# Attention block on eight cores: a second home for probs, head 15's scores ahead of head 14's transposes, and token transposes ahead of the modulation columns

## The chip, the cores and the metric

The kernel runs on all eight NeuronCores of one Trainium2 chip as one program. The cores exchange nothing: cores 0 to 3 work on the first batch element, cores 4 to 7 on the second, and each of the four owns a quarter of the queries. The time is the device time of the slowest core, in microseconds (us); every comparison here is of that time.

## The reference, cut to what matters

Two batches of 1024 tokens with 256 channels pass an adaLN block. From a condition c come six rows (shift, gain and gate for attention and for the feed-forward part); the attention has 16 heads of 128 channels, rotary positions and a causal mask; the feed-forward part is a base matrix plus a shared and six routed low-rank experts, of which two are chosen per token.

```
mod = silu(c) @ wmod                      # sa, ca, ga, sb, cb, gb
h = layernorm(x) * (1 + ca) + sa
q, k, v = h @ Wq + bq, h @ Wk + bk, h @ Wv + bv
q, k = rotary(q * scale), rotary(k)
attn = softmax(mask(q @ k.T))             # per head
x = x + ga * ((attn @ v) @ Wo + bo)
h = layernorm(x) * (1 + cb) + sb
x = x + gb * (h @ W_base + b_base + shared(h) + top2_experts(h))
```

Everything is float32. Where the kernel multiplies large operands it splits each into a high and a low part (names ending in _hi and _lo, type fp32r) and adds three passes: high x high, low x high, high x low.

## The kernel before, in words

The kernel is written by hand, engine by engine: each of the five instruction streams (SP for most DMAs, TensorE, ScalarE, VectorE, GpSimd, called POOL) is a fixed list, and semaphores alone order the engines against each other. An instruction that waits holds up everything behind it on its engine. The order of the lists is what the change touches.

**Head of the program.** SP issues the loads in the order tokens 0 and 1, wmod, tokens 2 and 3, identity, then the weights of Wk and Wq and the tables (lines 293 to 310). TensorE waits for a constant, runs WARM_UP = 5 matmuls on ones (keep_warm, line 367; each call shows as two matmuls in the profile, so five calls are x10), then waits for silu(c) and wmod and forms the shift and gain columns (modulation_columns, line 382; 16 matmuls of one column), waits for the identity and transposes the four token tiles of the first group (turn_tokens, line 393; 8 transposes), runs WARM_WAIT = 2 matmuls on ones, transposes the second group (8), and goes on with the keys and queries of head 0. Meanwhile VectorE takes the statistics of the tokens (L895, L898), takes over the columns (take_columns, L929), forms reciprocal and shift of the layernorm (scale_and_shift, L903 and L905), normalises some of the tiles (L910), and then makes the low parts of the tokens (tokens_rest_of, L917, and tokens_lo, L924) and rotates the first keys (L962). ScalarE's list in that stretch is: root of the first group, normalise tiles 0 and 1, split_hi of Wk (L689, which needs the DMA of wk_raw), root of the second group (L673), tokens_hi of the first group (L696, which needs the columns and the transposes), normalise tile 7, split_hi of Wq, tokens_hi of the second group.

**Loop over heads.** TensorE's list runs two heads ahead with keys and queries. For head h it issues the scores (score, line 451: the second tile of 128 queries has 1024 keys and six matmuls, the first has 512 keys and three), then keys and queries of head h + 2, the three groups of transposes of the probabilities (turn_probs, line 468), and, in odd heads, the gather of the pair (gather, line 493: probabilities times tokens, 48 matmuls), and in the heads after it values (line 511) and project (line 529) of the pair before. VectorE takes the row maximum of a score tile and writes the masked scores to probs (maximum, L951), ScalarE makes the exponential in place (exponential, L716) and splits off the high part of the turned probabilities (probs_hi, L730); VectorE makes the low part (probs_lo, L976). Since the last keys of the first tile fit into the empty corner of the second, merge_tiles copies three blocks across (L724 on ScalarE, L984 on VectorE). POOL adds the swapped halves of the rotary keys (L260) and makes their low part (L265). probs has one home of 1536 columns, so maximum(h) waits for the last transposes of h - 1 (t_ready).

PSUM: two banks called turned receive the transposes, three banks called work rotate over keys, queries, values, projections and gathers in the order that work_order lists (its semaphores are work_ready and work_freed). The last transposes of head 14 go to a work bank ("t2") and not to turned.

**Handover at the end.** The scores of head 14 stand inside the gather of heads 12 and 13. Then TensorE's list is: turn_probs(14, 0), turn_probs(14, 1), score(15, 1), turn_probs(14, 2), score(15, 0), values(12), values(13), turn_probs(15, 0), project(12), turn_probs(15, 1), project(13), turn_probs(15, 2), gather of heads 14 and 15. turn_probs(15, 0) waits for the exponential of head 15's second tile and for a count (pt_lo) that VectorE raises by hand once probs_lo(14, 2) and probs_lo(14, 1) are through:

```
if i == 0:
    pe.wait_ge(exp_done, nth(h, 1))
    if h >= 1:
        pe.wait_ge(pt_lo, turn_count(h - 1, 2))
```

Of the kernel before, what the change touches and what calls it, by code (L numbers as in the profile page):

```python
# [12 lines left out]
P = 128  # L13
# [7 lines left out]
WARM_UP, WARM_WAIT, WARM_ON = 5, 2, 4  # L21
# [32 lines left out]
def work_order():  # L54

    uses = []
    for h in STEPS:
        pair_done = h >= 2
        if h % 2 == 0:
            uses += [("k0", h + 2)] + [("o", h - 2)] * pair_done + [("q", h + 2), ("k1", h + 2)] + [("o", h - 1)] * pair_done  # L60
        else:
            uses += [("y", h - 3)] * pair_done + [("k0", h + 2), ("q", h + 2)]
            if h in GATE_HEADS:
                uses += [("gate", GATE_HEADS.index(h))]
            uses += [("y", h - 2)] * pair_done + [("k1", h + 2)]
            if h >= 0:
                uses += [("g0", h // 2), ("g1", h // 2)]
    h = HEADS
    uses += [("t2", h - 2), ("o", h - 4), ("o", h - 3), ("y", h - 4), ("y", h - 3), ("g0", h // 2 - 1), ("g1", h // 2 - 1)]
    uses += [("o", h - 2), ("o", h - 1), ("bias", 0), ("y", h - 2), ("y", h - 1)]  # L70
    return {use: n for n, use in enumerate(uses)}


def build(nc, dram, out):
    with ExitStack() as ctx:
# [27 lines left out]
        probs = sb("probs", [P, sum(TILE_KEYS)])  # L103
# [30 lines left out]
        wmod = [probs[:, 0:KC * CH].rearrange("p (k n) -> p k n", k=KC), wmod_late[:, 0], wmod_late[:, 1]]  # L134
# [91 lines left out]
        def prob_tile(t):  # L226
            return probs[:, PROB_AT[t]:PROB_AT[t] + TILE_KEYS[t]]
# [42 lines left out]
        def _(sp):  # L270
# [23 lines left out]
            load_tokens(1)  # L294
            load_modulation(0)
            load_tokens(2)
            load_tokens(3)
            sp.dma_start(ident[:, :], dram["ident"]).then_inc(ident_in, 16)
# [67 lines left out]
        def _(pe):  # L366
# [26 lines left out]
            def turn_tokens(g):  # L393

                for i in range(GT * g, GT * (g + 1)):
                    pe.wait_ge(*normalised[i])
                    for k in range(KC):
                        mm = nc.tensor.transpose(hT_ps[KC * g + k][:, i % GT * P:(i % GT + 1) * P],
                                                 x_sb[:, i, k * P:(k + 1) * P], ident[:, :])
                        if i % GT == GT - 1:  # L400
                            mm.then_inc(hT_ready, 1)
# [66 lines left out]
            def turn_probs(h, i):  # L468
# [17 lines left out]
                for n, (t, j) in enumerate(TURNS[i]):  # L486
                    at = PROB_AT[t] + j * P
                    mm = nc.tensor.transpose(out_ps[:, n * P:(n + 1) * P], probs[:, at:at + P], ident[:, :])  # L488
                    if n == 0 and (h, i) == (HEADS - 2, 2):
                        mm.then_inc(work_ready, 1)  # L490
# [178 lines left out]
        def _(act):  # L669
# [42 lines left out]
            def exponential(h, t):  # L712
# [3 lines left out]
                nc.scalar.activation(prob_tile(t), prob_tile(t), ACT.Exp, bias=neg_max[:, h % 2, t:t + 1], scale=-1.0,  # L716
                                     accum_out=row_sum[:, h % 2, t:t + 1]).then_inc(exp_done, 1)

            def merge_tiles(h):

                act.wait_ge(exp_done, QT * (h + 1))
                for g in range(MERGED):
                    rows = slice(g * OWN_IN_BLOCK, (g + 1) * OWN_IN_BLOCK)
                    last = nc.scalar.activation(prob_tile(1)[rows, (JB - MERGED + g) * P:N],  # L724
                                                prob_tile(0)[rows, g * P:MERGED * P], ACT.Copy)
                last.then_inc(merged, 1)
# [49 lines left out]
            for h in STEPS:  # L776
# [47 lines left out]
                elif h >= 1:  # L824
# [66 lines left out]
        def _(dve):  # L891
# [54 lines left out]
            def maximum(h, t):  # L946

                dve.wait_ge(s_ready, nth(h, t))
                if h >= 1:
                    dve.wait_ge(t_ready, turn_count(h - 1, 2))  # L950
                nc.vector.tensor_tensor_reduce(out=prob_tile(t), in0=scores[t][:, :],  # L951
# [27 lines left out]
            def merge_tiles(h):  # L979

                dve.wait_ge(exp_done, QT * (h + 1))
                for g in range(MERGED):
                    rows = slice(g * OWN_IN_BLOCK, (g + 1) * OWN_IN_BLOCK)
                    last = nc.vector.tensor_reduce(prob_tile(1)[rows, (JB - MERGED + g) * P:N],  # L984
                                                   prob_tile(0)[rows, g * P:MERGED * P].unsqueeze(2), AX.X, ALU.max)
# [166 lines left out]
            merge_tiles(h + 1)  # L1152
            values_lo(h - 1)
# [244 lines left out]
```

## Time and profile before

| what | us |
|---|---|
| median of three runs (lowest, highest) | 239.22 (238.09, 240.81) |
| profiled execution | 238.28 |
| its span on the slowest core (4) | 236.5 |
| spans of the eight cores | 232.9 to 236.5 |
| TensorE busy on core 4 | 218.9 (93%) |
| VectorE, ScalarE, POOL busy | 171.7, 144.9, 151.2 |

The profile is of one execution, and its rows are of core 4 unless another core is named. Times in rows are microseconds from the start of that core's span. A row of the timeline has the start, the length, the engine (PE is TensorE, PEld its weight loads, DVE is VectorE, ACT ScalarE, SPq the queue of SP), the line of the program, the operation, what it writes and reads with its shape, how many instructions were merged into the row (x), and in brackets the idle time of the engine before it with what ended that. Matmul ends are modelled. PEclk, the granted clock, is 1.00 at 2.4 GHz and 0.50 at 1.2 GHz.

### The profile page before, as it was taken

What the parts mean: (1) busy time and instruction counts of PE and PEld (TensorE: products, weight loads), DVE (VectorE), ACT (ScalarE), POOL (GpSimd) and SP (SyncE); (2) the same over time, 40 slices, a digit from 0 to 9 for tenths busy, and PEclk for the clock granted to TensorE, in tenths of its full rate; (3) what the DMA queues carried; (4) which work ended last, traced back from release to release, by engine and by line L of the source; (5) the groups of instructions that cost most, each with busy time, mean ns of one, the idle gap of its engine ahead of it and who ended that gap; (6) DMA issues with size and microseconds to landing.
All of it is one profiled execution on the core that took longest, in us unless ns stands there. A gap on an engine that the chain in (4) does not pass through costs nothing.

```text
span 236.5 us, 4040 instructions; the slowest of 8 cores (232.9 to 236.5 us)
## 1 busy us (share of the span) xinstructions
PE 218.9 (93%) x1292; PEld 189.8 (80%) x1292; DVE 171.7 (73%) x348; ACT 144.9 (61%) x307; POOL 151.2 (64%) x140
## 2 busy tenths in 40 slices
PE   6598988899999999999999899999999999979983
PEld 4576866698889888988897778987998897869871
DVE  2588878956797679667957788588848885792673
ACT  5365886945874588358816874587458545762450
POOL 2040384769980999199927998699469826887000
PEclk9679999999999999999999999999999999999999
DMA  6983376746454426443582252415311521110001
GB/s 143 303 279 100 80 156 176 158 99 147 105 155 104 124 69 153 112 92 71 102 242 80 55 145 69 133 44 157 69 44 46 155 69 46 44 47 0 3 1 44
DMA packets 22901, 24.98 MB, mean 106 GB/s; under 512 B 3952, under 2 KB 17760, under 8 KB 22880
## 3 DMA queue, kind: packets, MB, share of 16 engines
q1 hardware_dynamic: 22736, 24.72, 41.3%
q8 instruction: 11, 0.18, 0.4%
q14 instruction: 10, 0.08, 0.2%
q10 hardware_dynamic: 144, 0.00, 0.0%
HBM read 13.96 MB, written 0.26 MB: 60 GB/s over the span
## 4 chain that ended last, share of the span: by engine, by line
PE 69%; DVE 8%; ACT 6%; POOL 6%; issue 4%; DMA 4%; SPq 1%; DVEq 0%; ACTq 0%; POOLq 0%
PE work L506 22%; PE work L433 15%; PE scores L464 11%; PE turned L488 5%; PE work L535 5%; PE work L524 4%; DMA probs<-in_L_wmod 3%; ACT probs L716 2%; POOL turn L260 2%; POOL kT_lo L265 2%; PE work L446 2%; DVE turn L962 2%; PE work L388 1%; ACT kT_hi L737 1%; DMA swapped<-turn 1%
## 5 line engine op out<-in xcount | busy, mean ns | idle before, releaser
L265 POOL TENSOR_TENSOR kT_lo<-turn,kT_hi 128x512 fp32r<-128x512 f32 x30 | 38.5, 1296 | 38.9 <-ACT kT_hi L737 38.5
L260 POOL TENSOR_TENSOR turn<-turn,swapped 128x512 f32<-128x512 f32 x31 | 39.7, 1291 | 10.4 <-DMA swapped<-turn 10.3
L962 DVE SCALAR_TENSOR_TENSOR turn<-work,bk_t,rot_k 128x1024 f32<-128x1024 f32 x32 | 40.9, 1279 | 2.2 <-PE work L433 2.2
L506 PE MATMUL work<-pT_hi,h_tok_lo 128*128 128x512 f32 (+7 forms) x128 | 40.4, 315 | 0.0
L506 PE MATMUL work<-pT_hi,h_tok_hi 128*128 128x512 f32 (+7 forms) x128 | 40.3, 315 | 0.0
L506 PE MATMUL work<-pT_lo,h_tok_hi 128*128 128x512 f32 (+7 forms) x128 | 40.3, 315 | 0.0
L716 ACT ACTIVATE probs<-probs,neg_max 128x512 f32<-128x512 f32 (+1 forms) x32 | 29.8, 933 | 12.6 <-DVE neg_max L951 12.6
L951 DVE CUSTOM_DVE_ANT_0 probs<-scores,mask_t 128x512 f32<-128x512 f32 (+1 forms) x32 | 29.6, 954 | 9.2 <-PE scores L464 8.5
L976 DVE TENSOR_TENSOR pT_lo<-turned,pT_hi 128x384 fp32r<-128x384 f32 x47 | 25.7, 551 | 6.3 <-ACT pT_hi L730 6.3
L730 ACT ACTIVATE pT_hi<-turned 128x384 fp32r<-128x384 f32 x47 | 22.9, 490 | 9.0 <-PE turned L488 8.7
L488 PE MATMUL turned<-ident_t,probs 128*128 128x128 f32 x141 | 23.6, 279 | 3.7 <-DVE pT_lo L976 1.5
L506 PEld LDWEIGHTS work<-pT_hi,h_tok_hi 128*128 128x128 f32 x128 | 24.2, 189 | 1.4 <-issue 0.2
L506 PEld LDWEIGHTS work<-pT_lo,h_tok_hi 128*128 128x128 f32 x128 | 24.3, 189 | 1.1
L506 PEld LDWEIGHTS work<-pT_hi,h_tok_lo 128*128 128x128 f32 x128 | 24.2, 189 | 1.0
L737 ACT ACTIVATE kT_hi<-turn 128x512 fp32r<-128x512 f32 x32 | 19.9, 626 | 6.6 <-POOL turn L260 6.4
L990 DVE TENSOR_TENSOR gT_lo<-work,gT_hi 128x512 fp32r<-128x512 f32 x15 | 10.3, 690 | 18.1 <-ACT gT_hi L747 18.0
L488 PEld LDWEIGHTS turned<-ident_t,probs 128*128 128x128 f32 x141 | 16.0, 140 | 8.5 <-ACT probs L716 4.5
L433 PE MATMUL work<-hT_hi,wk_hi 128*128 128x512 f32 x64 | 20.7, 405 | 0.0
L464 PE MATMUL scores<-kT_hi,qT_hi 128*128 128x512 f32 x48 | 20.4, 425 | 0.3 <-ACT h_tok_lo L709 0.3
L433 PE MATMUL work<-hT_lo,wk_hi 128*128 128x512 f32 x64 | 20.1, 393 | 0.6 <-DVE hT_lo L924 0.6
L433 PE MATMUL work<-hT_hi,wk_lo 128*128 128x512 f32 x64 | 19.9, 392 | 0.0
L743 ACT ACTIVATE qT_hi<-turn_q 128x256 fp32r<-128x256 f32 x16 | 6.7, 416 | 21.6 <-DVE turn_q L1004 21.6
(172 smaller groups left out, 517.7 us busy)
## 6 DMA issues: line engine op xcount, KB each, us to landing
swapped<-turn SPq DMA_DIRECT2D x64, 128.0 KB, 2.3
wk_raw<-in_L_attn_Wk SPq DMA_DIRECT2D x8, 256.0 KB, 3.8
wq_raw<-in_L_attn_Wq SPq DMA_DIRECT2D x8, 256.0 KB, 4.7
swapped_q<-turn_q SPq DMA_DIRECT2D x32, 64.0 KB, 2.0
wv_raw<-in_L_attn_Wv SPq DMA_DIRECT2D x8, 256.0 KB, 3.3
wo_raw<-in_L_attn_Wo SPq DMA_DIRECT2D x8, 256.0 KB, 4.2
swapped<-in_x SPq DMA_DIRECT2D x4, 256.0 KB, 5.2
rot_k<-in_rot_k SPq DMA_DIRECT2D x2, 512.0 KB, 7.5
```

The lines of the kernel that those rows point to most:

```text
L260: engine.tensor_tensor(k_turned(h % 2, c), k_turned(h % 2, c), swapped[:, h % 2, c, :], ALU.add).then_inc(k_added, 1)
L265: engine.tensor_tensor(kT[1][:, h % 2, at], k_turned(h % 2, c), kT[0][:, h % 2, at], ALU.subtract).then_inc(k_lo, 1)
L433: mm = nc.tensor.matmul(out_ps[:, :], weight_at("k", x, h, kc, slice(e * DH, (e + 1) * DH)), hT[z][:, kc, c * CH:(c + 1) * CH], start=n == ...
L464: mm = nc.tensor.matmul(scores[t][:, c * CH:(c + 1) * CH], qT[x][:, h % 2, t * P:(t + 1) * P], kT[z][:, h % 2, c * CH:(c + 1) * CH], start ...
L488: mm = nc.tensor.transpose(out_ps[:, n * P:(n + 1) * P], probs[:, at:at + P], ident[:, :])
L506: mm = nc.tensor.matmul(out_ps[:, :, late:to], h_tok[x][:, j, k * P:(k + 1) * P], seen, start=j == GATHER_FIRST[0] and n == 0, stop=j == G ...
L716: nc.scalar.activation(prob_tile(t), prob_tile(t), ACT.Exp, bias=neg_max[:, h % 2, t:t + 1], scale=-1.0, accum_out=row_sum[:, h % 2, t:t + ...
L730: nc.scalar.activation(pt_place(0, h, i), turn_bank(h, i).rearrange("p (j x) -> p j x", x=P), ACT.Copy).then_inc(pt_hi, 1)
L737: nc.scalar.activation(kT[0][:, h % 2, c * CH:(c + 1) * CH], k_turned(h % 2, c), ACT.Copy).then_inc(k_hi, 1)
L951: nc.vector.tensor_tensor_reduce(out=prob_tile(t), in0=scores[t][:, :], in1=mask[:, PROB_AT[t]:PROB_AT[t] + TILE_KEYS[t]], scale=-1.0, sca ...
L962: nc.vector.scalar_tensor_tensor(out=turn[:, h % 2, c], in0=src, scalar=bk[:, h:h + 1], in1=rot_k[:, :, c * CH:(c + 1) * CH], op0=ALU.add, ...
L976: nc.vector.tensor_tensor(pt_place(1, h, i), turn_bank(h, i).rearrange("p (j x) -> p j x", x=P), pt_place(0, h, i), ALU.subtract).then_inc ...
```

## The change

Four edits go together. probs gets a second home, chosen by the head's parity, and maximum(h) waits for the transposes of h - 2 and no longer of h - 1. In the handover the scores of head 15 move ahead of the transposes of head 14, turn_probs(14, 2) behind values(13); ScalarE takes over head 14's merge, and its list and VectorE's follow the new order; work_order puts "t2" behind the two values. On ScalarE at head 13 the high part of the second half of head 14's keys moves ahead of the two query splits. In the head of the program the identity is loaded ahead of wmod, the first token transposes stand ahead of the columns and take the tiles in the order 2, 0, 3, 1, and the warm-up matmuls go from 5 to 9 and from 2 to 6. Everything that reads or writes probs takes the head as well: prob_tile(t) becomes prob_tile(h, t).

```diff
-WARM_UP, WARM_WAIT, WARM_ON = 5, 2, 4
+WARM_UP, WARM_WAIT, WARM_ON = 9, 6, 4
+TURN_FIRST = ((2, 0, 3, 1), (4, 5, 6, 7))
...
-    uses += [("t2", h - 2), ("o", h - 4), ("o", h - 3), ("y", h - 4), ("y", h - 3), ("g0", h // 2 - 1), ("g1", h // 2 - 1)]
+    uses += [("o", h - 4), ("o", h - 3), ("t2", h - 2), ("y", h - 4), ("y", h - 3), ("g0", h // 2 - 1), ("g1", h // 2 - 1)]
...
-        probs = sb("probs", [P, sum(TILE_KEYS)])
+        probs = sb("probs", [P, 2, sum(TILE_KEYS)])
...
             load_tokens(1)
+            sp.dma_start(ident[:, :], dram["ident"]).then_inc(ident_in, 16)
             load_modulation(0)
             load_tokens(2)
             load_tokens(3)
-            sp.dma_start(ident[:, :], dram["ident"]).then_inc(ident_in, 16)
...
             keep_warm(work[0], WARM_UP)
+            pe.wait_ge(ident_in, 16)
+            turn_tokens(0)
             pe.wait_ge(silu_ok, 4)
             for a in (SHIFT, GAIN):
                 modulation_columns(0, a)
-            pe.wait_ge(ident_in, 16)
-            turn_tokens(0)
             keep_warm(work[0], WARM_WAIT)
             turn_tokens(1)
```

TensorE's list at the handover (h is 14):

```diff
+            score(h + 1, 1)
             turn_probs(h, 0)
+            score(h + 1, 0)
             turn_probs(h, 1)
-            score(h + 1, 1)
-            turn_probs(h, 2)
-            score(h + 1, 0)
             values(h - 2)
             values(h - 1)
+            turn_probs(h, 2)
             turn_probs(h + 1, 0)
```

ScalarE's list, first in the odd heads of the loop, then at the handover:

```diff
+                    if h == HEADS - 3:
+                        keys_hi(h + 1, 1)
                     queries_hi(h + 1)
                     queries_hi(h + 2)
-                    keys_hi(h + 1, 1)
+                    if h < HEADS - 3:
+                        keys_hi(h + 1, 1)
...
             exponential(h, 0)
+            merge_tiles(h)
             gathered_hi(h // 2 - 1, 1)
-            for i in range(len(TURNS)):
-                probs_hi(h, i)
+            probs_hi(h, 0)
+            exponential(h + 1, 1)
             split_hi("o", h // 2 - 1)
+            probs_hi(h, 1)
             values_hi(h - 2)
-            exponential(h + 1, 1)
             exponential(h + 1, 0)
             values_hi(h - 1)
+            probs_hi(h, 2)
             probs_hi(h + 1, 0)
```

VectorE, first the wait of maximum, then its list at the handover:

```diff
-                if h >= 1:
-                    dve.wait_ge(t_ready, turn_count(h - 1, 2))
+                if h >= 2:
+                    dve.wait_ge(t_ready, turn_count(h - 2, 2))
...
             maximum(h, 0)
-            merge_tiles(h)
+            maximum(h + 1, 1)
             gathered_lo(h // 2 - 1, 1)
             probs_lo(h, 0)
-            maximum(h + 1, 1)
-            probs_lo(h, 2)
             maximum(h + 1, 0)
             probs_lo(h, 1)
+            values_lo(h - 2)
+            values_lo(h - 1)
+            inverse(h)
+            probs_lo(h, 2)
             dve.wait_ge(work_freed, freed("t2", h))
             dve.wait_ge(pt_lo, turn_count(h, 1))
             nc.vector.sem_inc(pt_lo, 1)
-            values_lo(h - 2)
-            inverse(h)
             merge_tiles(h + 1)
-            values_lo(h - 1)
```

## Rows read from the trace of the kernel before

**Rows 1.** Spans and granted clock of the cores that ended last.

```profile
core 4: 236.5 us, clock 0.986
...
core 6: 236.4 us, clock 0.999
```

**Rows 2.** Stages of core 4: start:end, length, then each engine's busy time.

```profile
40.00:190.00 150.00, 147.21 (x891) 129.44 (x890) 114.50 (x215) 97.71 (x210) 118.26 (x97) 1.00 0.45 109
```

**Rows 3.** Same view, two stretches of the head; clock, DMA share, GB/s end it.

```profile
8.00:9.00 1.00, 0.51 (x3) 0.54 (x3) 0.00 (x0) 0.00 (x0) 0.00 (x0) 0.52 1.10 354
14.00:15.00 1.00, 1.00 (x4) 0.78 (x3) 0.46 (x1) 1.00 (x2) 0.00 (x0) 0.57 1.02 376
```

**Rows 4.** Timeline of core 4, TensorE, head of the program.

```profile
1.41 3.99 PE L369 MATMUL work<-ones 128*128 128x256 f32 x10 [1.41 <-POOL lower L1281]
8.49 3.54 PE L388 MATMUL work<-c_silu,probs 128*128 128x1 f32 x16 [3.09 <-DMA probs<-in_L_wmod]
11.89 1.95 PE L398 MATMUL turned<-ident_t,swapped 128*128 128x128 f32 x8
...
15.11 1.05 PE L398 MATMUL scores<-ident_t,swapped 128*128 128x128 f32 x8
```

**Rows 5.** Timeline of core 4, VectorE, the same stretch.

```profile
14.54 1.42 DVE L917 SCALAR_TENSOR_TENSOR turn<-turned,mod_col,hT_hi 128x512 f32<-128x512 f32 x2 [0.62 <-ACT hT_hi L696]
```

**Rows 6.** Timeline of core 7, all engines, the same stretch.

```profile
12.87 0.63 ACT L689 ACTIVATE wk_hi<-wk_raw 128x512 fp32r<-128x512 f32 x1 [5.22 <-DMA wk_raw<-in_L_attn_Wk]
...
13.72 0.18 DVE L903 RECIPROCAL rstd<-rstd 128x4 f32<-128x4 f32 x1 [0.57 <-ACT rstd L673]
13.93 0.94 DVE L905 SCALAR_TENSOR_TENSOR shift<-mv,rstd 128x4 f32<-128x4 f32 x1
```

**Rows 7.** Timeline of core 4, TensorE, handover from head 13 to 15.

```profile
198.38 0.50 PE L464 MATMUL scores<-kT_lo,qT_hi 128*128 128x512 f32 x1 [0.41 <-POOL kT_lo L265]
...
208.09 0.52 PE L488 MATMUL turned<-ident_t,probs 128*128 128x128 f32 x3 [0.98 <-DVEq L1149]
...
210.53 0.36 PE L535 MATMUL work<-wo_hi,oT_hi 128*128 128x256 f32 x1 [0.65 <-DVE oT_lo L1000]
...
211.56 0.48 PE L506 MATMUL work<-pT_hi,h_tok_hi 128*128 128x512 f32 x1
```

**Rows 8.** Waits of VectorE, 46 to 196 us: total, times, longest.

```profile
DVE probs L951 <- PE scores L464: 4.5, 6, 0.8
```

**Rows 9.** Timeline of core 4, SP's queue: issue of the identity's load.

```profile
3.27 0.47 SPq L298 DMA_DIRECT2D ident_t<-in_ident  x1
```

**Rows 10.** Timeline of core 4, TensorE at 2.4 GHz, second columns and warm-ups.

```profile
223.45 1.84 PE L388 MATMUL scores<-c_silu,wmod_late 128*128 128x1 f32 x16
225.15 1.97 PE L369 MATMUL scores<-ones 128*128 128x256 f32 x8
```

**Rows 11.** Timelines of core 4, ScalarE, POOL, VectorE, around the handover.

```profile
190.12 1.25 ACT L724 ACTIVATE probs<-probs 32x384 f32<-32x384 f32 x3
...
196.35 0.61 ACT L737 ACTIVATE kT_hi<-turn 128x512 fp32r<-128x512 f32 x1
...
197.04 1.28 POOL L265 TENSOR_TENSOR kT_lo<-turn,kT_hi 128x512 fp32r<-128x512 f32 x1 [5.96 <-ACT kT_hi L737]
...
198.91 1.22 DVE L951 CUSTOM_DVE_ANT_0 probs<-scores,mask_t 128x1024 f32<-128x1024 f32 x1 [2.01 <-PE scores L464]
...
206.43 0.38 ACT L756 ACTIVATE oT_hi<-work 128x256 fp32r<-128x256 f32 x1
206.71 1.14 ACT L716 ACTIVATE probs<-probs,neg_max 128x1024 f32<-128x1024 f32 x1
...
207.84 0.71 ACT L716 ACTIVATE probs<-probs,neg_max 128x512 f32<-128x512 f32 x1
```

**Rows 12.** Page, costliest groups: xcount, busy, mean ns, idle before, releaser.

```profile
L976 DVE TENSOR_TENSOR pT_lo<-turned,pT_hi 128x384 fp32r<-128x384 f32 x47 | 25.7, 551 | 6.3 <-ACT pT_hi L730 6.3
L730 ACT ACTIVATE pT_hi<-turned 128x384 fp32r<-128x384 f32 x47 | 22.9, 490 | 9.0 <-PE turned L488 8.7
```

More of the change, by code:

```diff
@@ L133, in build @@
         x_sb = swapped[:].rearrange("p a c n -> p (a c n)").rearrange("p (t c) -> p t c", c=DIM)
-        wmod = [probs[:, 0:KC * CH].rearrange("p (k n) -> p k n", k=KC), wmod_late[:, 0], wmod_late[:, 1]]
+        wmod = [probs[:, 0, 0:KC * CH].rearrange("p (k n) -> p k n", k=KC), wmod_late[:, 0], wmod_late[:, 1]]
         late = turn[:].rearrange("p a b c n -> p (a b c n)")
@@ L224, in pt_place, with prob_tile @@
             return pT[x][:, h % 2, TURN_SLOTS[i], :]
-        def prob_tile(t):
-            return probs[:, PROB_AT[t]:PROB_AT[t] + TILE_KEYS[t]]
+        def prob_tile(h, t):
+            return probs[:, h % 2, PROB_AT[t]:PROB_AT[t] + TILE_KEYS[t]]
         def k_turned(g, c):
@@ L393, in turn_tokens @@
             def turn_tokens(g):
-                for i in range(GT * g, GT * (g + 1)):
+                for i in TURN_FIRST[g]:
                     pe.wait_ge(*normalised[i])
@@ L399, in turn_tokens @@
                                                  x_sb[:, i, k * P:(k + 1) * P], ident[:, :])
-                        if i % GT == GT - 1:
+                        if i == TURN_FIRST[g][-1]:
                             mm.then_inc(hT_ready, 1)
@@ L487, in turn_probs @@
                     at = PROB_AT[t] + j * P
-                    mm = nc.tensor.transpose(out_ps[:, n * P:(n + 1) * P], probs[:, at:at + P], ident[:, :])
+                    mm = nc.tensor.transpose(out_ps[:, n * P:(n + 1) * P], probs[:, h % 2, at:at + P], ident[:, :])
                     if n == 0 and (h, i) == (HEADS - 2, 2):
@@ L715, in exponential @@
                     act.wait_ge(inv_done, h - 1)
-                nc.scalar.activation(prob_tile(t), prob_tile(t), ACT.Exp, bias=neg_max[:, h % 2, t:t + 1], scale=-1.0,
+                nc.scalar.activation(prob_tile(h, t), prob_tile(h, t), ACT.Exp, bias=neg_max[:, h % 2, t:t + 1], scale=-1.0,
                                      accum_out=row_sum[:, h % 2, t:t + 1]).then_inc(exp_done, 1)
@@ L723, in merge_tiles @@
                     rows = slice(g * OWN_IN_BLOCK, (g + 1) * OWN_IN_BLOCK)
-                    last = nc.scalar.activation(prob_tile(1)[rows, (JB - MERGED + g) * P:N],
-                                                prob_tile(0)[rows, g * P:MERGED * P], ACT.Copy)
+                    last = nc.scalar.activation(prob_tile(h, 1)[rows, (JB - MERGED + g) * P:N],
+                                                prob_tile(h, 0)[rows, g * P:MERGED * P], ACT.Copy)
                 last.then_inc(merged, 1)
@@ L948, in maximum @@
                 dve.wait_ge(s_ready, nth(h, t))
-                if h >= 1:
-                    dve.wait_ge(t_ready, turn_count(h - 1, 2))
-                nc.vector.tensor_tensor_reduce(out=prob_tile(t), in0=scores[t][:, :],
+                if h >= 2:
+                    dve.wait_ge(t_ready, turn_count(h - 2, 2))
+                nc.vector.tensor_tensor_reduce(out=prob_tile(h, t), in0=scores[t][:, :],
                                                in1=mask[:, PROB_AT[t]:PROB_AT[t] + TILE_KEYS[t]], scale=-1.0,
@@ L983, in merge_tiles @@
                     rows = slice(g * OWN_IN_BLOCK, (g + 1) * OWN_IN_BLOCK)
-                    last = nc.vector.tensor_reduce(prob_tile(1)[rows, (JB - MERGED + g) * P:N],
-                                                   prob_tile(0)[rows, g * P:MERGED * P].unsqueeze(2), AX.X, ALU.max)
+                    last = nc.vector.tensor_reduce(prob_tile(h, 1)[rows, (JB - MERGED + g) * P:N],
+                                                   prob_tile(h, 0)[rows, g * P:MERGED * P].unsqueeze(2), AX.X, ALU.max)
                 last.then_inc(merged, 1)
```

## The prediction

> **What bounds the kernel now.** I read the cores first [rows 1]: the time is that of the slowest core, and cores 4 and 6 lie 0.1 us apart, so a gain on one core only hands the end to the next. Then the stages of core 4 by windows [rows 2]: from 40 to 190 us TensorE is busy 147.21 of 150 us. Nothing of the change can shorten that stretch, so two ends are left: the head (0 to 23 us) and the handover from head 13 to head 15 (196 to 212 us).
>
> The head, on core 4. TensorE warms up until 5.40, waits 3.09 us for the first columns of wmod, and the granted clock falls to half (1.2 GHz) in just that pause; it is back only between 14 and 15 us [rows 3, 4]. In between the sixteen column matmuls take 3.54 us and eight transposes 1.95 us, where the later eight take 1.05 [rows 4]. VectorE then sits idle 0.62 us for ScalarE's hT_hi, which waited for those transposes [rows 5]. That is what the change goes for. But most cores are not held there. On core 7 ScalarE waits 5.22 us for the DMA of wk_raw, and the square root of the second token group stands behind that split in its queue; VectorE waits for it until 13.72 and has no idle time from there to its first rotation [rows 6]. The same pattern stands on five of the eight cores (1, 3, 5, 6, 7).
>
> The handover, on core 4. TensorE waits 0.41 us for kT_lo of head 14, then 0.98 us before head 15's first transposes, then 0.65 us for oT_lo of head 13 [rows 7]: 2.04 us in all, the most that the reorder can give.
>
> **The change part by part.**
>
> 1. Two homes for probs. The maximum of head h no longer waits for the transposes of h-1. In the loop this is worth nothing: from 46 to 196 us the maximum waits for scores alone, 4.5 us in six places [rows 8], since TensorE issues the scores of h behind the transposes of h-1 anyway. Only head 15 can use the second home. The Trainium skill, page Perfetto Trace Analysis, section Optimization Strategy, says that consistent bubbles can mean too few buffers; by that rule the second home would buy some of those 4.5 us. By the row it buys none of them, because the buffer is not what is waited for, and I take none; what the rule would make of the handover is the first rival.
>
> 2. Identity earlier, in front of wmod and token loads 2 and 3. Its issue takes 0.47 us of SP's queue [rows 9], its 64 KB at 354 GB/s [rows 3] 0.2 us of the transfers. So these three land 0.2 to 0.5 us later (0.2 taken, since the DMA engines are full in that stretch). Cover: on core 4 the columns wait for transposes by then, and on the five cores of the pattern the wk_raw wait is later still.
>
> 3. Nine warm-ups for five, transposes before columns. Five calls took 3.99 us [rows 4], 0.80 each, partly at half clock; four calls at full clock take 1.97 us, 0.49 each [rows 10]. Nine calls end at 1.41 + 9 x 0.80 = 8.6, or, if the clock is up after the fifth, at 5.40 + 4 x 0.49 = 7.4. Eight transposes at full clock (1.05) end at 8.5 to 9.7, sixteen columns at full clock (1.84 [rows 10]) at 10.4 to 11.5. I take 11.0, where before it was 12.03. With the idle 0.62 the gain on core 4 lies between 0.6 and 1.6 us; I take 1.0, because the shift and the normalising between them keep their length. On cores of the pattern it is 0, or up to 0.4 where ScalarE's wq split and with it POOL's come sooner. On the slowest cores I book -0.2 (bounds -1.0 and, with the clock down, +1.5: then nine calls, 1.95 and 3.54 end at 14.1, behind core 7's 13.72).
>
> 4. Six warm-ups for two before the second transposes. At full clock 6 x 0.49 = 2.9 us, from 11.0 to 13.9; at 0.80 each 4.8, to 15.8. The second transposes began at 15.11 [rows 4]. They also wait for the last token tile, which ScalarE normalises only after the shift (on core 7 after 14.9). So 0, with that as the cover; without it, and at half clock, +0.7.
>
> 5. Handover. keys_hi(14, 1) is moved ahead of two query splits, so POOL's kT_lo need not start at 197.04 after waiting 5.96 us [rows 11]. The score's last pass comes 0.4 to 0.6 us earlier (0.6 taken); the maximum starts at 198.3 and not 198.91. From there by durations of rows 11: maximum 1.22 to 199.5, exponential 1.14 to 200.7, keys_hi(15, 1) 0.61 to 201.3, POOL kT_lo 1.28 to 202.6, last matmul of head 15's first score 0.50 [rows 7] to 203.1, its maximum 1.22 to 204.4. VectorE's gathered_lo(6, 1) is queued behind that maximum, and TensorE's values(12) wait for it: a new wait of some 0.8 us (TensorE has issued head 15's second score and turn_probs(14, 1) by about 204.3, gathered_lo ends at 205.1). Then ScalarE, which has taken over head 14's merge (1.25), works without a gap: exponential 1.14, split of wo 0.61, pT_hi 0.49, oT_hi 0.38, exponential 0.71, oT_hi 0.38, pT_hi 0.49, together 4.2, some 0.3 less for overlaps: 208.3. VectorE's pT_lo 0.55 [rows 12] makes 208.9, and its signal, 0.2 later, lets turn_probs(15, 0) start at 209.1. It started at 208.09: 1.0 us later, because probs_hi(14, 2), the exponential of the second tile and both values_hi now stand ahead of it, and turn_probs(15, 0) still waits on the count that probs_lo(14, 2) completes. From there to the gather it took 211.56 - 208.09 = 3.47 us, 0.65 of it the wait for oT_lo, which is now ready long before: 2.8, so 211.9. VectorE's merge (1.25) and two pT_lo, the second after ScalarE's pT_hi, give 212.0 to 212.1. I take 212.1, half a microsecond **later**. Ends: -1.2 (0.6 of the early POOL chain and 0.65 kept, nothing lost) and +1.2.
>
> Sum on the slowest cores: -0.2 + 0 + 0.5 = +0.3 us. Core 6 (236.4), which is of the wk_raw pattern, would then set the end, not core 4. The profiled execution took 238.28 us, 236.5 of it the span; it lies 0.94 below the median of 239.22, on which I put the difference: 239.5.
>
> **Rivals.**
>
> Faster: the handover closes up. If ScalarE's chain is shorter than I add it up, or POOL's 0.6 us runs through, TensorE's 2.04 us of waits shrink to a few tenths, and on a run where wk_raw lands early on all cores the head gives 1.0: -2.7, 236.5. For it: all eight cores show the same waits in the handover, and core 4 shows the head's gap. Against it: ScalarE has more to do ahead of turn_probs(15, 0), not less. It is also where the rule on buffers would lead.
>
> Slower: the clock falls in the handover. Values(12) start at 205.1; with values(13) and turn_probs(14, 2) that is twelve matmuls and three transposes, some 1.8 us, since six and three took 211.56 - 210.53 = 1.03 [rows 7]. So TensorE has no work from about 207 to 209.1, in one piece. In the head it fell in a pause of 3.09 us [rows 3, 4]; after the 0.98 us ahead of turn_probs(15, 0) the clock held (the gather's first matmul takes 0.48 [rows 7]). [...] In the head it took some 6 us to come back; six at half clock cost 3: 242.5. The Trainium skill, page Perfetto Trace Analysis, section Matmul Optimizations, says that the engine scales its power with utilisation, so that matmuls should run back to back; this rule speaks against this pause and for the extra warm-ups, and no row shows a pause of two microseconds.
>
> Head slower: the clock is down through columns and the six warm-ups; with 4.8 us for these the slow cores lose about 1.5: 241.2 with the handover's 0.5 and a little of part 2.
>
> Does not do what it says: neither end moves by half a microsecond, 239.2; I count it with the likeliest.
>
> **Chances.** No measurable change (part by part as above) 0.66, range of its own 238.2 to 240.8; handover closes up 0.16; clock falls in the handover 0.10; head slower 0.08. About 1% is what a measurement of this kernel can tell from no change, since the three runs lie between 238.09 and 240.81; that is 236.8 and 241.6. Faster by over 1%: most of the first rival, 0.14. Slower by over 1%: the clock rival and half of the last, 0.14. Same: the rest, 0.66 + 0.02 + 0.04 = 0.72. The range leaves out 0.1 at either end: 236.8 to 241.9.
>
> **What would show it.** Part 3: on core 4 the first transposes before the columns, columns in under 2 us, granted clock 1.0 from 8 to 15 us; on a wk_raw core VectorE's reciprocal still behind ScalarE's root and that behind the DMA. Part 5: no wait for kT_lo in head 14's score; a wait of values(12) for gT_lo; turn_probs(15, 0) about 1 us later, measured from that score, with probs_lo(14, 2) just ahead; no wait of project(13) for oT_lo. Wrong would be: from the last pass of head 14's first score to the first gather of heads 14 and 15 less than 13.2 us (211.56 - 198.38 now; I say 14.3, 0.6 of it from the earlier score), a first rotation of keys more than 0.7 us earlier on the cores of the pattern, or half clock after 205 us.

## The result, and the profile after

The changed kernel took **240.65 us** (median; 240.42 to 242.71), the kernel before, run beside it, 239.42 us: a ratio of 1.007, 95% interval 1.0043 to 1.0097. It is slower by 0.7%, some 1.2 us where +0.3 was forecast; the predicted time, 239.5, lies 1.15 us below. A mean span or a time at half clock below is over all cores of the timed executions, without those in which one die ran disturbed; times inside a core are of the profiled execution.

The page of after: the slowest core's span, and the granted clock in forty slices. Behind it two lines of the view of the cores.

```profile
span 238.8 us, 4070 instructions; the slowest of 8 cores (236.0 to 238.8 us)
...
PEclk9979999999999999999999999999999999979999
```

```profile
core 0: 238.8 us, clock 0.985
...
core 4: 237.2 us, clock 0.997
```

Core 4, which set the end before [rows 1], has lost nearly all of its half clock and yet is 0.7 us longer. On core 0 the clock falls a second time, in slice 36 (209 to 215 us), which lies in the handover. TensorE's timeline of core 4 in after, the head, against [rows 4]:

```profile
1.41 6.88 PE L370 MATMUL work<-ones 128*128 128x256 f32 x18 [1.41 <-POOL lower L1286]
8.12 1.04 PE L399 MATMUL turned<-ident_t,swapped 128*128 128x128 f32 x8
10.06 1.92 PE L389 MATMUL work<-c_silu,probs 128*128 128x1 f32 x16 [0.90 <-DMA probs<-in_L_wmod]
11.84 2.84 PE L370 MATMUL work<-ones 128*128 128x256 f32 x12
15.16 1.36 PE L399 MATMUL scores<-ident_t,swapped 128*128 128x128 f32 x8 [0.49 <-DVE swapped L916]
```

Transposes and columns run at full clock now, but the columns wait 0.90 us for wmod, end at 11.98 where they ended at 12.03, and the second transposes start at 15.16, no earlier than 15.11. Core 2 in the same view, and behind it its stage by windows (the third number from the end is the granted clock):

```profile
11.99 5.47 PE L370 MATMUL work<-ones 128*128 128x256 f32 x12
17.25 1.36 PE L399 MATMUL scores<-ident_t,swapped 128*128 128x128 f32 x8
```

```profile
14.00:16.00 2.00, 2.00 (x7) 1.55 (x6) 1.96 (x5) 1.21 (x3) 1.42 (x3) 0.50 1.04 257
```

Here the six warm-ups run at 1.2 GHz and hold the second transposes until 17.25. Cores 0, 1, 2 and 7 are like this (4.13 to 5.47 us for the six), the other four like core 4. But half clock on these four is not the whole loss: from the last of the three passes of head 0's queries (its first matmul, hT_lo with wq_hi) to the first gather it took 27.3 to 28.0 us on all cores before and takes 28.3 to 30.1 on all cores now. The chain starts at the first swapped keys. Core 4 of after, SP's queue and VectorE, then the transfers between 21 and 22.5 us (queue: packets, MB, share of 16 engines; issue: count, KB, median us to landing):

```profile
20.62 1.17 SPq L326 DMA_DIRECT2D swapped<-turn  x2
21.82 2.15 SPq L326 DMA_DIRECT2D swapped_q<-turn_q  x2
...
24.70 0.69 DVE L261 TENSOR_TENSOR turn<-turn,swapped 128x512 f32<-128x512 f32 x1 [1.53 <-DMA swapped<-turn]
```

```profile
q8 instruction: 1, 0.02, 4.7%
...
swapped<-turn SPq DMA_DIRECT2D x2, 128.0 KB, 3.1
```

A packet of the instruction queue, 16 KB of code in one piece, moves beside the swap, which takes 3.1 us to land. The kernel before once more (the run called again, below), same core:

```profile
21.66 1.16 SPq L325 DMA_DIRECT2D swapped<-turn  x2
22.87 1.25 SPq L325 DMA_DIRECT2D swapped_q<-turn_q  x2
...
24.69 0.69 DVE L260 TENSOR_TENSOR turn<-turn,swapped 128x512 f32<-128x512 f32 x1 [0.49 <-DMA swapped<-turn]
```

```profile
swapped<-turn SPq DMA_DIRECT2D x2, 128.0 KB, 2.3
```

No code moves there in that stretch. Issued 1.04 us later than in after, the swap is taken up at the same time.

The handover of core 4 in after, TensorE, against [rows 7]:

```profile
198.24 0.39 PE L465 MATMUL scores<-kT_lo,qT_hi 128*128 128x512 f32 x1
...
205.62 0.36 PE L525 MATMUL work<-gT_hi,wv_hi 128*128 128x256 f32 x1 [0.67 <-DVE gT_lo L996]
...
209.51 0.52 PE L489 MATMUL turned<-ident_t,probs 128*128 128x128 f32 x3 [1.88 <-DVEq L1157]
...
212.33 0.47 PE L507 MATMUL work<-pT_hi,h_tok_hi 128*128 128x512 f32 x1 [0.24 <-DVE pT_lo L982]
```

The wait for kT_lo and the one of project(13) are gone; the new wait of values(12) is there, and a pause of 1.88 us ahead of head 15's transposes. From the start of head 14's score to the first gather of the last pair it takes 15.33 us, before 14.99. Core 0 in the same view, then its window:

```profile
210.06 0.52 PE L489 MATMUL turned<-ident_t,probs 128*128 128x128 f32 x3 [1.89 <-DVEq L1157]
211.12 0.69 PE L489 MATMUL turned<-ident_t,probs 128*128 128x128 f32 x3
212.90 0.84 PE L489 MATMUL turned<-ident_t,probs 128*128 128x128 f32 x3
213.39 0.78 PE L507 MATMUL work<-pT_hi,h_tok_hi 128*128 128x512 f32 x1
```

```profile
211.00:213.00 2.00, 2.00 (x13) 2.00 (x12) 1.43 (x4) 1.11 (x3) 0.06 (x1) 0.57 0.38 124
```

The same pause, and behind it the transposes take 0.84 us and not 0.49 at a granted clock of 0.57: the clock rival, on one core of eight here.

### The profile page after: what moved, and what is told of

The parts are those of the page before. It is cut to its first block and busy times, and to the rows that moved or that the text cites. A ratio compares the mean times of both kernels' runs of the same rounds, so it can differ in the third digit from the quotient of the medians.

```text
span 238.8 us, 4070 instructions; the slowest of 8 cores (236.0 to 238.8 us)
## 1 busy us (share of the span) xinstructions
PE 223.0 (93%) x1308; PEld 193.4 (81%) x1308; DVE 171.6 (72%) x345; ACT 146.2 (61%) x310; POOL 152.1 (64%) x140
## 5 line engine op out<-in xcount | busy, mean ns | idle before, releaser
L489 PE MATMUL turned<-ident_t,probs 128*128 128x128 f32 x141 | 24.2, 284 | 3.8 <-DVEq L1157 1.9
L507 PEld LDWEIGHTS work<-pT_hi,h_tok_hi 128*128 128x128 f32 x128 | 24.5, 191 | 1.5 <-issue 0.2
L489 PEld LDWEIGHTS turned<-ident_t,probs 128*128 128x128 f32 x141 | 16.4, 142 | 8.8 <-ACT probs L717 2.9
L465 PE MATMUL scores<-kT_hi,qT_lo 128*128 128x512 f32 x48 | 18.9, 394 | 1.1 <-DVE qT_lo L1014 1.1
```

The costliest lines, as they stand in the source:

```text
L465: mm = nc.tensor.matmul(scores[t][:, c * CH:(c + 1) * CH], qT[x][:, h % 2, t * P:(t + 1) * P], kT[z][:, h % 2, c * CH:(c + 1) * CH], start ...
L507: mm = nc.tensor.matmul(out_ps[:, :, late:to], h_tok[x][:, j, k * P:(k + 1) * P], seen, start=j == GATHER_FIRST[0] and n == 0, stop=j == G ...
```

## The experiments

**Theories.** Three causes could make up the 1.2 us: the six warm-ups, by their time at half clock or by the work that they put in front of others ("six warm-ups"); the place of the code fetch, which the eight added calls move ("code"); the handover's pause and the clock behind it ("clock"). Against the last stands that the handover merely has a longer chain. In the table, span is the mean over cores. The next four columns are of the profiled execution: fetch is the start of the first 16 KB packet of the instruction queue (least to greatest of the cores), swap the mean wait of VectorE for the first swapped keys, gather the mean time from the last pass of queries(0) to the first gather, handover that from head 14's score to the last pair's first gather.

| kernel | ratio to before (95%) | span | fetch | swap | gather | handover |
|---|---|---|---|---|---|---|
| again (before itself) | 0.9986 (0.9959, 1.0014) | 235.98 | 26.4 to 29.2 | 0.46 | 27.5 | 15.0 |
| after | 1.0070 (1.0043, 1.0097) | 237.08 | 21.6 to 23.5 | 1.66 | 28.8 | 15.3, one 15.85 |
| head | 1.0053 (1.0022, 1.0084) | 236.78 | 20.3 to 28.0 | 1.56 | 28.4 | 15.0 |
| tail | 1.0041 (1.0009, 1.0072) | 236.92 | 25.2 to 29.5 | 0.40 | 27.6 | 15.3 to 16.4 |
| warm | 1.0007 (0.9976, 1.0038) | 236.04 | 25.4 to 26.9 | 0.59 | 27.4 | 15.3, two 16.4 and more |
| pad | 1.0016 (0.9984, 1.0049) | 236.36 | 22.7 to 28.2 | 0.89 | 28.4 | 15.0 |
| five | 1.0103 (1.0064, 1.0142) | 238.19 | 22.2 to 26.1 | 0.57 | 28.3 | 15.3, one 16.07 |
| wide | 0.9976 (0.9946, 1.0006) | 235.27 | 23.4 to 27.9 | 0.45 | 27.6 | 15.0 |
| padhead | 1.0046 (1.0017, 1.0074) | 236.84 | 21.0 to 23.3 | 2.03 | 29.2 | 15.0 |
| fill | 1.0035 (1.0008, 1.0062) | 236.48 | 23.9 to 28.7 | 0.48 | 27.8 | 15.3 |
| warmhead | 0.9968 (0.9938, 0.9998) | 235.23 | 24.3 to 27.1 | 0.66 | 27.2 | 15.0 |
| identact | 0.9984 (0.9955, 1.0013) | 235.53 | 22.9 to 29.7 | 0.80 | 27.9 | 15.0 |
| keys | 0.9932 (0.9908, 0.9956) | 234.79 | 24.9 to 27.7 | 0.64 | 27.3 | 14.3 |

### Which half, and is it the chip

**again**, the kernel before without an edit. 

> The kernel before, unchanged, as a control. Its ratio to itself is 1.000. Theory 'loads': the first transfer of swapped keys lands late in the changed kernel because the identity stands ahead of wmod; then VectorE waits for it 0.4 to 0.5 us here on every core, as in the profile before, and the queue issues the swapped queries in 1.25 us. Rival 'chip': the two profiles were taken under different conditions; then the wait is 1.5 us or more here too.

239.14 us. The waits for the first swapped keys are 0.42 to 0.49 us on all cores: the late swap belongs to the change.

**head**:

```diff
-WARM_UP, WARM_WAIT, WARM_ON = 5, 2, 4
+WARM_UP, WARM_WAIT, WARM_ON = 9, 6, 4
...
+            pe.wait_ge(ident_in, 16)
+            turn_tokens(0)
             pe.wait_ge(silu_ok, 4)
...
-            turn_tokens(0)
             keep_warm(work[0], WARM_WAIT)
```

The identity's load and TURN_FIRST go with it.

> The kernel before with the head's edits alone (identity ahead of wmod, token transposes ahead of the columns, nine and six warm-ups). Theory 'head': most of the changed kernel's 1.2 us come from here, as later loads and as six warm-ups at half clock on some cores: 240.3, ratio 1.004, first gather 1 us later than in the control on the slow cores. Rival 'tail': the loss is the handover's pause, with the clock down behind it: 239.4, ratio 1.000.

**tail**, against the changed kernel:

```diff
-WARM_UP, WARM_WAIT, WARM_ON = 9, 6, 4
+WARM_UP, WARM_WAIT, WARM_ON = 5, 2, 4
...
-            turn_tokens(0)
             pe.wait_ge(silu_ok, 4)
...
+            turn_tokens(0)
             keep_warm(work[0], WARM_WAIT)
```

> The changed kernel with the head of the kernel before (identity, transposes, warm-ups as before): two homes and the handover alone. Theory 'head': 0.35 us from head 14's score to the first gather and nothing else, 239.75, ratio 1.0015. Rival 'tail': the pause of 1.9 us before head 15's transposes takes the clock down on some cores, 1 us or more there: 240.6, ratio 1.005.

240.57 and 240.44 us: neither theory alone. Each half loses, 0.80 and 0.94 us of the mean span; the whole loses 1.1, less than their sum. In tail five of eight cores had 15.7 to 16.4 us in the handover, the other three 15.3; in after it was one core of eight (15.85).

**warm**, the changed kernel with

```diff
-WARM_UP, WARM_WAIT, WARM_ON = 9, 6, 4
+WARM_UP, WARM_WAIT, WARM_ON = 9, 2, 4
```

> The changed kernel with two warm-up matmuls and not six between the columns and the second token transposes. Theory 'six warm-ups': on the cores whose clock falls in them they stand in front of the second transposes, 1.3 to 2.6 us longer than at full clock; two take 1 to 1.8 us and not 2.8 to 5.5, and the slow cores get 0.7 to 1.0 us back: 239.8, ratio to the kernel before 1.002. Rival 'loads': the second transposes wait for the last token tile anyway and the loss stands behind them in late transfers: 240.6, ratio 1.005.

239.98 us, 1.04 us less of the mean span than after: the four calls cost nearly all of the loss. But the swap's wait went with them, from 1.66 to 0.59 us, which their half clock does not explain.

### Work or code

**pad**, the kernel before with

```diff
             keep_warm(work[0], WARM_UP)
+            for _ in range(8):
+                nc.tensor.matmul(work[0][:, 0:1], ones[:, :], ones[:, 0:1], start=True, stop=True)
```

> The kernel before with eight matmuls of one column on ones behind the five warm-ups, in TensorE's wait for wmod: as many instructions more as nine and six warm-ups have over five and two, hardly any work, and every load and every order as before. Theory 'code': TensorE's next 16 KB of code is then fetched at 21 to 23 us and not at 26 to 29, beside the first transfer of swapped keys, which lands late: VectorE waits 1.4 to 2.2 us for it and not 0.45, the first gather comes 1 us later on most cores, 239.8 to 240.0, ratio 1.003. Rival 'loads and warm-ups' (identity ahead of wmod, six warm-ups ahead of the second transposes): nothing of that is in this kernel, the wait stays 0.45, 239.2, ratio 1.000.

240.05 us. Half a hit: on cores 5 and 6 the fetch moved to 22.7 and 22.8, the wait was 2.25 and 2.05 us and the gather 31.3 and 31.1 us behind the queries; on the other six it stayed at 26.3 to 28.2 and the wait at 0.44 to 0.49.

**five**, the changed kernel with

```diff
-WARM_UP, WARM_WAIT, WARM_ON = 9, 6, 4
+WARM_UP, WARM_WAIT, WARM_ON = 5, 6, 4
```

> The changed kernel with five warm-ups and not nine at the start; the six between columns and second transposes stay. It has as many instructions as nine and two. Theory 'code': the fetch falls at 25 to 27 us and the first swapped keys are waited for 0.4 to 0.9 us, as with nine and two; what is left of the six warm-ups is their own half clock: 240.2, ratio 1.003. Rival 'six warm-ups': they, by themselves, delay the loads behind them; the wait stays 1.5 us or more and the time 240.6, ratio 1.005.

241.47 us, outside both. The swap's wait fell, as "code" has it (0.44 to 0.52 us on seven cores, 1.27 on core 1, whose fetch is earliest but one), but behind five calls the columns run wholly or partly at half clock on seven cores, the six take 4.5 to 5.5 us on every core, and the second transposes start at 17.2 on the mean, 1.7 us later than in after. So work in front of the second transposes does cost where it runs at half clock that long.

**wide**, the head's edits with

```diff
-                for _ in range(times):
-                    nc.tensor.matmul(bank[:, 0:DIM], ones[:, :], ones[:, :].unsqueeze(1).broadcast_to([P, KC, P]),
+                for n in [4] * (times // 2) + [2] * (times % 2):
+                    nc.tensor.matmul(bank[:, 0:n * P], ones[:, :], ones[:, :].unsqueeze(1).broadcast_to([P, n, P]),
```

> The head's edits alone with nine and six warm-ups, written as matmuls of 512 columns in place of 256: the same columns in eight calls and not fifteen, one more than the kernel before has. Theory 'code': with the instructions gone the fetch falls at 25 us or later, the first swapped keys are waited for 0.5 to 0.9 us on every core, queries to first gather takes 27.2 to 27.6 us and not 28.5; against the head's edits with 256 columns 1 us less: 239.4, ratio 1.000. Rival 'six warm-ups': their work delays what stands behind them, whatever the number of instructions: wait 1.4 us and more, 240.5, ratio 1.005.

238.95 us, 1.5 us less of the mean span than head. Core 6 shows the pair best, because up to the second transposes hardly anything differs; head first, and its instruction queue between 20.5 and 24.5 us; then wide:

```profile
11.62 4.52 PE L370 MATMUL work<-ones 128*128 128x256 f32 x12
15.97 1.04 PE L399 MATMUL scores<-ident_t,swapped 128*128 128x128 f32 x8
...
21.86 2.71 SPq L326 DMA_DIRECT2D swapped_q<-turn_q  x2
...
25.20 0.69 DVE L261 TENSOR_TENSOR turn<-turn,swapped 128x512 f32<-128x512 f32 x1 [1.99 <-DMA swapped<-turn]
...
48.29 0.47 PE L507 MATMUL work<-pT_hi,h_tok_hi 128*128 128x512 f32 x1 [0.24 <-DVE pT_lo L977]
```

```profile
q8 instruction: 1, 0.02, 2.4%
```

```profile
11.56 4.52 PE L370 MATMUL work<-ones 128*128 128x512 f32 x6
15.91 1.32 PE L399 MATMUL scores<-ident_t,swapped 128*128 128x128 f32 x8
...
22.54 1.24 SPq L326 DMA_DIRECT2D swapped_q<-turn_q  x2
24.35 0.69 DVE L261 TENSOR_TENSOR turn<-turn,swapped 128x512 f32<-128x512 f32 x1 [0.45 <-DMA swapped<-turn]
...
47.46 0.47 PE L507 MATMUL work<-pT_hi,h_tok_hi 128*128 128x512 f32 x1 [0.22 <-DVE pT_lo L977]
```

The same six warm-ups of 4.52 us at half clock, half the instructions, and the swap, issued 0.7 us later (as the transfer behind it shows), is there 0.85 us earlier. The packet starts at 22.00 us in head; in wide no code moves in that stretch, the packet starts at 27.94.

**padhead**, the head's edits with nine and two warm-ups and

```diff
             keep_warm(work[0], WARM_WAIT)
+            for _ in range(4):
+                nc.tensor.matmul(work[0][:, 0:1], ones[:, :], ones[:, 0:1], start=True, stop=True)
```

> The head's edits with nine and two warm-ups, and four matmuls of one column behind the two: as many instructions as with six, hardly any work. Theory 'code': the fetch is at 21 to 23 us again on most cores, the first swapped keys are waited for 1.4 us and more, and 1 us is lost against the same kernel without the four: 239.9, ratio 1.002. Rival 'six warm-ups': nothing is lost, 238.8, ratio 0.997.

240.62 us, 1.6 us more of the mean span than the same without the four (warmhead). The four are about 1 us of work, and the second transposes start no later for it (14.62 us on the mean, in warmhead 14.65). All eight fetches lie at 21.0 to 23.3 and all eight waits at 1.4 to 2.6 us. VectorE on core 6, warmhead and then padhead:

```profile
24.14 0.69 DVE L261 TENSOR_TENSOR turn<-turn,swapped 128x512 f32<-128x512 f32 x1 [0.90 <-DMA swapped<-turn]
```

```profile
24.99 0.69 DVE L261 TENSOR_TENSOR turn<-turn,swapped 128x512 f32<-128x512 f32 x1 [2.64 <-DMA swapped<-turn]
```

Taken away (wide) and put in (padhead), it is the instructions and not their work. The record of the fetch names a queue and no engine. That it is TensorE's code is read from its moving with these, and from the count: on core 4 of again the trace has 11 such packets and 2798 instructions of TensorE, about 250 to a packet, where VectorE, the next, has 469 in all.

Take all 112 cores of the fourteen traces, and the time of the fetch behind the last pass of queries(0). Where it came up to 3.4 us behind, all 25 cores waited 1.27 to 2.64 us for the first swap and the gather came 27.7 to 31.3 us after the queries. At 3.6 to 4.6 us the first swap was waited for 0.39 to 0.72 us, but the gather still took 28.0 to 29.2 us on these 13 cores, because a later transfer of swapped halves landed late (2.8 to 4.5 us from its issue). At 6.1 us and more, 71 of 74 took less than 28.0, median 27.4. Two of these 74 waited 1.35 and 1.44 us for the swap with no code packet beside it, so the packet is not the only thing that can make it late.

### The handover's pause

**fill**, the tail with

```diff
             turn_probs(h, 2)
+            pe.wait_ge(max_done, nth(h + 1, 1))
+            keep_warm(scores[1], 3)
             turn_probs(h + 1, 0)
```

> The handover's edits alone (head as before), with three warm-up matmuls on a free score bank in TensorE's pause of 1.9 us between the last transposes of head 14 and the first of head 15; nothing that the result needs comes earlier or later. Theory 'clock': the pause lets the granted clock fall on several cores, and what lies behind it takes up to 1.1 us longer there; filled, all cores keep the clock, score to first gather is 15.3 us on each: 239.7, ratio 1.0015, with a lower share of half clock over the cores. Rival 'chain': the loss of the handover is its chain of waits alone; 240.4 as without the three.

239.99 us. The handover takes 15.32 to 15.36 us on all eight cores, and the time at half clock (one minus the granted clock, times two, times the span) is 6.0 us on the mean against 9.2 in tail and 6.4 before; the mean span falls by 0.44 us (standard error 0.18, and the two ratios' intervals overlap, so the eight equal handovers are the firmer sign). Core 1, tail first, then fill:

```profile
209.67 0.52 PE L488 MATMUL turned<-ident_t,probs 128*128 128x128 f32 x3 [1.90 <-DVEq L1156]
...
211.18 0.84 PE L488 MATMUL turned<-ident_t,probs 128*128 128x128 f32 x3
...
213.59 0.48 PE L506 MATMUL work<-pT_hi,h_tok_hi 128*128 128x512 f32 x1
```

```profile
205.75 1.46 PE L369 MATMUL scores<-ones 128*128 128x256 f32 x6
207.80 0.52 PE L488 MATMUL turned<-ident_t,probs 128*128 128x128 f32 x3 [0.59 <-DVEq L1158]
208.86 0.49 PE L488 MATMUL turned<-ident_t,probs 128*128 128x128 f32 x3
...
210.62 0.47 PE L506 MATMUL work<-pT_hi,h_tok_hi 128*128 128x512 f32 x1 [0.23 <-DVE pT_lo L983]
```

From the first transposes of head 15 to the gather: 3.92 us, and 2.82 with the pause filled. Over the four kernels with the pause open (after, tail, warm, five) the clock fell there on 9 of 32 cores. The three warm-ups make nothing earlier by themselves; of the 0.5 us of mean span that fill still loses, 0.35 is the chain.

### What is left as a gain

**warmhead**, the head's edits with

```diff
-WARM_UP, WARM_WAIT, WARM_ON = 9, 6, 4
+WARM_UP, WARM_WAIT, WARM_ON = 9, 2, 4
```

> The kernel before with the head's edits alone and two warm-ups, not six, between columns and second transposes (nine at the start). If what the head loses is the six warm-ups and the code fetch that they move, the head's reorder is left as a gain: the cores' mean falls by 0.9 us, as the two kernels with and without it differ, 238.4, ratio 0.996. Rival 'wk_raw': most cores wait for the load of wk_raw whatever TensorE does; 239.1, ratio 1.000.

238.81 us, 0.75 us less of the mean span than before. The second transposes start at 14.65 on the mean, in again at 15.66. Core 4, again first, then warmhead:

```profile
16.21 1.91 PE L398 MATMUL scores<-ident_t,swapped 128*128 128x128 f32 x8
```

```profile
15.65 2.03 PE L399 MATMUL scores<-ident_t,swapped 128*128 128x128 f32 x8 [1.95 <-DVE swapped L911]
```

In again TensorE comes to them without a wait, so it was TensorE that was late; in warmhead it is there first and waits for the tokens.

**keys**, warmhead with

```diff
+                    if h == HEADS - 3:
+                        keys_hi(h + 1, 1)
                     queries_hi(h + 1)
                     queries_hi(h + 2)
-                    keys_hi(h + 1, 1)
+                    if h < HEADS - 3:
+                        keys_hi(h + 1, 1)
```

> The head's edits with nine and two warm-ups, and of the handover only the high part of the second half of head 14's keys ahead of the two query splits of head 13. The step of the prediction: the score no longer waits 0.41 us for kT_lo and its last pass comes 0.4 to 0.6 us earlier, so score to first gather takes 14.4 to 14.6 us and not 15.0: 238.3, ratio 0.995. Rival 'next wait': the 0.4 us come back as longer waits behind it, at turn_probs of head 15, and it stays at 15.0: 238.8.

**238.09 us**, faster than both kernels (ratio to before 0.9932, 0.9908 to 0.9956), with 0.43 us less of the mean span than warmhead (standard error 0.16). Core 4:

```profile
197.62 0.39 PE L465 MATMUL scores<-kT_lo,qT_hi 128*128 128x512 f32 x1
...
207.23 0.52 PE L489 MATMUL turned<-ident_t,probs 128*128 128x128 f32 x3 [0.98 <-DVEq L1153]
...
209.67 0.36 PE L536 MATMUL work<-wo_hi,oT_hi 128*128 128x256 f32 x1 [0.65 <-DVE oT_lo L1004]
...
210.70 0.48 PE L507 MATMUL work<-pT_hi,h_tok_hi 128*128 128x512 f32 x1
```

The waits of 0.98 and 0.65 us behind the score stand as before [rows 7]; the one for kT_lo is gone, and the handover is 14.3 us on all cores where it was 15.0.

**identact**, warmhead with

```diff
-            sp.dma_start(ident[:, :], dram["ident"]).then_inc(ident_in, 16)
...
+            act.dma_start(ident[:, :], dram["ident"]).then_inc(ident_in, 16)
```

> The head's edits with nine and two warm-ups, the identity issued on ScalarE's queue behind c and not on SP's ahead of wmod. Theory 'identity ahead of wmod': the columns, which wait for wmod on most cores, start 0.3 to 0.7 us earlier and part of it, 0.2 to 0.4 us, reaches the end: 238.5. Rival 'late loads': it makes no difference that can be told, 238.8, since later loads set the end of the head.

239.75 us, with an interval that holds both. The columns start at 9.50 on the mean, in warmhead at 9.23: not earlier. But that does not clear the place of the identity. Core 0, SP's queue and TensorE:

```profile
1.75 0.46 SPq L288 DMA_DIRECT2D probs<-in_L_wmod  x1
...
9.39 1.92 PE L388 MATMUL work<-c_silu,probs 128*128 128x1 f32 x16
```

wmod is issued 0.5 us earlier than in warmhead (1.75 against 2.25) and lands at 8.83 on the mean against 9.08. On seven of eight cores the columns no longer wait for it; they follow the first transposes, which start later here (8.42 against 7.80, on six cores after a wait for normalised tokens). So the run moved the wait, and what wmod's delay costs it does not show. Over all traces, wmod lands at 8.3 to 8.9 on the mean in the five with the identity behind it on SP's queue, and at 9.1 to 9.5 in the eight with the identity ahead.

## Why the prediction was right or wrong

1. **Two homes worth nothing in the loop: held.** From the first gather to head 14's score it is 148.1 to 149.1 us in after, 148.1 to 149.8 before. Nothing of the 4.5 us [rows 8] was to be had by a second home.

2. **Identity earlier, hidden: its cover missed.** wmod landed some 0.7 us later (9.36 on the mean of the eight kernels with the identity ahead, 8.68 of the five without), where 0.2 to 0.5 was said. The columns started later (9.66 on the mean; 8.83 in again), and the cover that was named, "on core 4 the columns wait for transposes by then", was not there: seven of eight cores wait 0.27 to 1.30 us for wmod. Whether that reaches the end no run isolates.

3. **Head reorder, -0.2 on the slow cores: mis-sized.** The step that failed is "most cores are not held there". With two warm-ups between columns and second transposes the reorder is worth 0.75 us on the mean core. In again TensorE's columns, transposes and two warm-ups, mostly at half clock, end at 15.7 on the mean, just where the second transposes start, without a wait on seven of eight cores; in warmhead they end at 12.3, and the transposes wait for the tokens until 14.65. The wait for wk_raw [rows 6] was real (in after core 7 still waits 3.73 us for it, and the reciprocal follows at 12.26), but it did not end last. (The pattern stood on core 2 too, with 0.48 us; the prediction counts five cores without it.)

4. **Six warm-ups, "so 0, with that as the cover": the step that failed.** As work they had the cover: wide, with the same columns, is as fast as warmhead (235.27 against 235.23); with five warm-ups at the start and not nine they had none (five). What the step left out is that they are instructions. They brought a code fetch forward into the swap's transfers, for 1.04 us (warm against after) to 1.55 (warmhead against head) of the mean span. The rival of the slower head (0.08) had the place right and the cause wrong: it named their half clock. The Trainium skill, page Runtime: NRT & Kernel Launch, section Instruction fetch mechanics, says that a sequencer fetches blocks of 16 KiB over a DMA queue of its own and that crossing into one is mostly hidden; the packets agree, "hidden" held only where the fetch missed the swap, and the measurement decides.

5. **Handover, +0.5: held in its mechanism.** Said and measured: score 0.6 earlier, 0.57 (1.24 us after its start, before 1.81); new wait 0.8, 0.67; turn_probs(15, 0) 1.0 later, 0.99; to the gather +0.5, +0.34; from the first score's last pass to the gather 14.3, 14.09. The 0.6 of the keys by itself is worth 0.68 in the handover (keys, 14.31 against 14.99), so the reorder costs 1.02 there by difference; no run has it alone.

6. **Clock in the handover, 0.10: too low a chance, too high a price.** Half clock after 205 us was one of the prediction's own signs of being wrong, and it stands on core 0 of after. With the pause open the clock fell on 9 of 32 cores and cost up to 1.2 us there, 0.44 on the mean from tail to fill, where 3 was said. By the rule on utilisation in the Trainium skill (page Perfetto Trace Analysis, section Matmul Optimizations), which spoke against the pause, filling it should help; fill agrees. For the extra warm-ups the rule gave clock and no time: wide was 3.0 us at half clock, warmhead 7.3, with the same span.

The sum, put together from differences between runs: the head's reorder -0.75, code +1.04 to +1.55, handover's chain +0.35, its clock +0.44, together +1.1 to +1.6 where +0.3 was said; measured +1.1 of the mean span. That a small loss was forecast and a small loss came is in part luck: a gain made too small and a cost left out partly cancelled. **Open:** why with one number of instructions the fetch is early on some cores and late on others (head 6 of 8, pad 2 of 8, padhead 8 of 8), and why head and tail lose more apart than together. Part of the latter may be the clock, which fell in the handover on five cores in tail and on one in after.

## What to carry to other kernels

Filler on an engine need not be free where the engine waits anyway: here its instructions moved the code fetch and cost 1 to 1.6 us. So look where the instruction queue's packets lie beside the transfers that a chain waits for, and write filler in few, wide instructions (here eight calls for fifteen gave 1.5 us back). A pause that a reorder gathers into one piece can cost the clock behind it, as the 1.9 us did on 9 of 32 cores; fill it, or don't make it. When several edits go together, run the cheapest one alone: here one ScalarE instruction moved, with the reorder of the head, made a gain of 0.7%.

## What the runs showed of the hardware

- One 16 KB code packet, 0.9 to 1.7 us long where it hit, came with a 256 KB swap beside it that was 0.8 to 2.2 us late, on 25 cores of 25; on 21 of them SP's issue of the next transfer (two instructions) took 1.9 to 2.9 us and not 1.25.
- The clock can fall while TensorE has work. In head, wide and after it fell in the columns or the six warm-ups behind them on 12 of the 15 cores that waited 0.62 to 1.46 us for wmod ahead of the columns, and on none of the 9 that waited 0.40 us or not at all.
- More full clock was not more speed: wide spent 3.0 us at half clock on the mean core, warmhead 7.3, with the same span (235.27 and 235.23).
- One load of 64 KB put ahead of another on SP's queue moved the latter's issue by 0.5 us (1.75 to 2.25) and its landing by 0.7 (8.68 to 9.36, means of five and eight kernels).
